# Softplus of a selective-scan block: the second pass over the PSUM bank moved from ScalarE to VectorE, with new schedule tables and the routed layer's bias as a VectorE add

## The chip, the cores and the metric

One NeuronCore of one Trainium2 chip runs the whole kernel in one launch. The metric is the device time of an execution in microseconds; a kernel's time is the median of its runs. Four engines compute side by side, each with its own instruction stream: TensorE (PE in the profile, its weight loads PEld), VectorE (DVE), ScalarE (ACT) and GpSimd (POOL). SyncE (SP) issues most DMAs. Streams meet only through semaphores.

## The reference, cut to what matters

Input `x` is 4 x 2048 x 256, float32. `x = x + LN(mamba(LN(x)))`, then `x = x + LN(ffn(LN(x)))`, all layer norms over the last axis.

```python
# mamba: 512 inner channels, 16 states, 4 conv taps
xr, z = split(x @ in_proj_w.T)
xc = silu(causal_conv(xr) + conv_b)
dt_in, B, C = split(xc @ x_proj_w.T)
dt = softplus(dt_in @ dt_proj_w.T + dt_proj_b)
h[t] = exp(dt[t] * A) * h[t-1] + dt[t] * B[t] * xc[t]      # per channel and state
y[t] = sum over states of h[t] * C[t];  out = ((y + xc * D) * silu(z)) @ out_proj_w.T
# ffn: the position alone picks one of 8 experts
idx = argmax(position_code @ sign(tile_sigs).T)
out[b, s] = W[idx[s]] @ x[b, s] + b[idx[s]]
```

## The kernel before, in words

**The scan stage.** The 4 x 2048 tokens are 16 chunks of 512. A chunk `c` is 64 units: state `g` (16 of them) by channel block `d` (4 blocks of 128 partitions), unit `n = 4 g + d`. For each unit ScalarE makes `dA = exp(dt * A)` (`decay`, L734; 7 buffers, so that it can run a few units ahead of the scans) and one of four scaled tiles `v` of the next state (`scale_u`, L746); TensorE transposes `v` into one of two PSUM banks `bx` (L958); VectorE scans (L1184) into `hb`. After the four scans of a state GpSimd saves the last column (L566, not in the last chunk of a batch, so not in chunks 3, 7, 11 and 15) and multiplies the state's `hb` by `C` (L573, called hc below); TensorE adds the product into `y` (`sum_states`, L974). TensorE takes these sums 11 units late (`LAG`): at unit `n` it takes unit `n - 11`, so the sums of state 14 come at unit 3 of the next chunk. TensorE works strictly in order: while it waits for a sum it transposes nothing.

**The jobs beside the units.** The projections, convolution, softplus, gate and output of the neighbouring chunks are jobs (T, X, C, K, XP, BT, D, U, Y, O, Z), placed by hand-filled tables: `PIECES` says at which unit TensorE fills one of the two banks `turn`, `DVE_OUT` and `ACT_OUT` at which unit VectorE and ScalarE read it, `STATS`, `APPLY` and `AGGR_AT` place the layer norms, `SUM_LATE` the first sums of a chunk, `POOL_AT` GpSimd's other work by state, `SP_EXP` and `SP_LOG` the two long passes of the softplus on ScalarE. `CYCLE` is the order in which the jobs take the two banks; a fill waits until the bank's last reader is done.

**The softplus.** It is max(a, 0) + ln(1 + exp(-|a|)) with a = bank + bias. Job D of a block fills a bank (L919); VectorE writes max(a, 0) into `dt` (L1164), then ScalarE reads the same bank and writes |a| into `spt` (L697); the bank is free when both are done. At unit 29 ScalarE takes Exp of -`spt` over all four blocks (L721), at unit 35 Ln (L725, with a table load before it and one for the next Exp behind it, L734). GpSimd adds the log to `dt` (L531, job log) and multiplies by `xc` (L537, job u); the chain ends in job U, which gives the next chunk its `uT`.

**The end and the routed layer.** After the scans the last chunk is finished (L1314 to L1345). Then the 2048 positions are sorted by expert into 23 tiles of 128 positions by 4 batches, in a loop over six buffers. Per tile `k`: GpSimd gathers tile `k + 4` (L647), scatters tile `k` in four DMAs (L656, after VectorE's residual add) and copies the row numbers of tile `k + 5` (L642), which the next gather waits for. VectorE: `o_invert` of `k - 1` (L1389, L1391), `g_stat` of `k + 2` (L1375), its moments (L1382, L1384), the output's statistics (L1402), the residual add of `k - 1` (L1413). ScalarE: roots (L825, L843), norms (L831), evacuations (L838), the output norm out of PSUM (`o_apply`, L849). TensorE: transposes (L1082), per half tile one matmul of a row of ones with the bias (L1094) and four with the expert's weights (L1098); the expert number is read into a register (L1089).

Lines that say what the rows below need:

```python
# TensorE, in the loop over units n of chunk c (L1020 to L1030)
turn_v(c, n)
if n < LAG and c:
    sum_states(c - 1, UNITS - LAG + n)
...
if n > max(SUM_LATE):
    sum_states(c, n - LAG)
# turn_v: the bank of a unit is free when the scan two units before it is done
wait(pe, scan_done, unit - 1)
# sum_states
if d == 0:
    pe.wait_ge(hc_done, G * c + g + 1)
```

Of the kernel before, what the change touches and what calls it, by code (L numbers as in the profile page):

```python
# [87 lines left out]
POOL_AT = {"x1_0": 1, "x1_1": 4, "halo": 7, "log_0": 9, "log_1": 9, "u_0": 10, "u_1": 11, "root": 12, "scale": 13,  # L90
           "weight": 13, "bias": 14}
# [1408 lines left out]
```

## Time and profile before

| | us |
|---|---|
| median of 3 runs | 2007.0 (2006.72 to 2008.46) |
| the profiled execution | 2004.51 |
| its span, first to last instruction | 2002.7 |
| opening, to the first scan | 0 to 69.4 |
| 16 chunks of scans | 69.4 to 1768.6 |
| the last chunk's end, the first gathers | 1768.6 to about 1800 |
| routed layer, 23 tiles | about 1800 to 2002.7 |

The profiled execution is one program run; its durations make up the prediction's terms. The span is 1.8 us shorter than that execution's time. A row of the windows view gives an engine's busy time in a stretch; a row of the timeline a start, a duration and the instruction; a row of the waits view who waited for whom.

### The profile page before, as it was taken

Reading aid. Unit: us, or ns where it says so; the run is one execution under the profiler, and the core shown is the slowest. Engines: PE = TensorE matmul, PEld = TensorE weight load, DVE = VectorE, ACT = ScalarE, POOL = GpSimd, SP = SyncE. Lnnn points to the kernel's source line nnn. Section 1 sums busy time; section 2 is a strip of 40 time slices with the busy share of each in tenths; the row PEclk is TensorE's granted clock in tenths of the full one; section 3 lists DMA queues with packets and bytes.
Section 4 is the critical chain, followed back from the end, with each engine's and each line's share of the span. In section 5 each row is a group of like instructions: output and inputs, shape, how many; then the busy total and the mean of one; then the engine's idle time right before and its main releaser. Section 6 shows DMA issues by size and latency. Waiting matters only on the chain. (4 is left out here: it accounts for less than half of the span.)

```text
span 2002.7 us, 33722 instructions
## 1 busy us (share of the span) xinstructions
PE 1892.9 (95%) x11880; PEld 1443.3 (72%) x11881; DVE 1751.0 (87%) x2521; ACT 1761.5 (88%) x2880; POOL 1678.4 (84%) x945
## 2 busy tenths in 40 slices
PE   7889999999999999999999999999999998958996
PEld 4567778787777777777778787777777777745654
DVE  5888999999989999999999999989899998866675
ACT  2998999999999999999999999999999998846665
POOL 0598797989898998989898989898998989773766
PEclk9999999999999999999999999999999999988999
DMA  2111111121112111021212111211121110322231
GB/s 75 58 49 43 49 39 42 48 68 45 65 48 67 47 59 57 30 86 33 80 38 75 38 65 43 70 48 65 48 65 37 40 62 32 127 69 68 96 103 50
DMA packets 75844, 116.52 MB, mean 58 GB/s; under 512 B 12901, under 2 KB 38001, under 8 KB 75393
## 3 DMA queue, kind: packets, MB, share of 16 engines
q1 hardware_dynamic: 67442, 97.61, 15.6%
q0 software_dynamic: 8240, 16.81, 2.6%
q8 instruction: 94, 1.54, 0.3%
q14 instruction: 68, 0.56, 0.1%
HBM read 100.72 MB, written 20.99 MB: 61 GB/s over the span
## 5 line engine op out<-in xcount | busy, mean ns | idle before, releaser
L573 POOL TENSOR_TENSOR hb<-hb,cc 128x2048 f32<-128x2048 f32 x255 | 1161.1, 4556 | 57.6 <-DVE hb L1184 37.0
L1184 DVE TENSOR_TENSOR_SCAN hb<-dA,state,bx 128x512 f32<-128x512 f32 x768 | 946.8, 1265 | 68.4 <-PE bx L958 66.5
L734 ACT ACTIVATE dA<-dt,neg_a 128x512 f32<-128x512 f32 x1024 | 732.3, 715 | 40.7 <-DVE hb L1184 37.7
L746 ACT ACTIVATE v<-uT,bT 128x512 f32<-128x512 f32 x1020 | 726.5, 712 | 0.0
L958 PEld LDWEIGHTS bx<-params,v 128*128 128x128 f32 x4096 | 479.7, 141 | 291.3 <-issue 152.9
L958 PE MATMUL bx<-params,v 128*128 128x128 f32 x4096 | 622.1, 276 | 37.5 <-ACT v L746 20.2
L974 PE MATMUL y<-params,hb 128*128 128x128 f32 x4080 | 591.6, 274 | 7.7 <-POOL hb L573 7.6
L974 PEld LDWEIGHTS y<-params,hb 128*128 128x128 f32 x4080 | 475.6, 142 | 10.4 <-POOL hb L573 9.7
L1184 DVE TENSOR_TENSOR_SCAN hb<-dA,bx 128x512 f32<-128x512 f32 x256 | 301.2, 1207 | 39.0 <-PE bx L958 38.3
L907 PE MATMUL turn<-xr,conv_diag 128*128 128x512 f32 x384 | 187.0, 598 | 3.7 <-DVE xc L1139 3.7
L656 POOL DMA_INDIRECT out<-dt,row x92 | 92.4, 1005 | 59.9 <-DVE dt L1413 34.7
L902 PE MATMUL turn<-xnT,w_in 128*128 128x512 f32 x256 | 128.6, 612 | 0.9 <-DVE xnT L1151 0.9
L926 PE MATMUL turn<-xnT,w_in 128*128 128x512 f32 x256 | 128.5, 594 | 0.0
L938 PE MATMUL turn<-w_out,yg 128*128 128x256 f32 x480 | 123.5, 380 | 0.0
L566 POOL COPY state<-hb 128x4 f32<-128x4 f32 x192 | 36.5, 190 | 101.7 <-DVE hb L1184 100.5
L907 PEld LDWEIGHTS turn<-xr,conv_diag 128*128 128x128 f32 x384 | 63.9, 192 | 39.2 <-issue 33.9
L938 PEld LDWEIGHTS turn<-w_out,yg 128*128 128x128 f32 x480 | 81.8, 190 | 6.1
L691 ACT ACTIVATE xc<-turn,cb_half 128x512 f32<-128x512 f32 x64 | 43.7, 682 | 38.8 <-DVE turn L1134 37.8
L537 POOL TENSOR_TENSOR spt<-dt,xc 128x512 f32<-128x512 f32 x60 | 75.6, 1284 | 0.0
L531 POOL TENSOR_TENSOR dt<-dt,spt 128x512 f32<-128x512 f32 x60 | 74.7, 1282 | 0.0
L965 PE MATMUL y<-skip_diag,xc 128*128 128x128 f32 x512 | 68.0, 276 | 0.0
L965 PEld LDWEIGHTS y<-skip_diag,xc 128*128 128x128 f32 x512 | 62.2, 192 | 0.5 <-DVE yg L1173 0.3
(171 smaller groups left out, 2118.5 us busy)
## 6 DMA issues: line engine op xcount, KB each, us to landing
cc<-c_scratch SPq DMA_DIRECT2D x256, 256.0 KB, 3.2
xf<-in_x SPq DMA_DIRECT2D x17, 512.0 KB, 3.6
xb<-in_x SPq DMA_DIRECT2D x15, 512.0 KB, 4.8
x_rows<-ob SPq DMA_DIRECT2D x15, 512.0 KB, 3.2
xc<-in_ffn_w SPq DMA_DIRECT2D x1, 2048.0 KB
out<-dt,row POOLq DMA_INDIRECT x92, 2.4
w_in<-in_in_w SPq DMA_DIRECT2D x1, 1024.0 KB, 6.9
w_out<-in_out_w SPq DMA_DIRECT2D x1, 512.0 KB, 5.6
```

Of the source, the lines that this page charges most:

```text
L573: nc.gpsimd.tensor_tensor(hb[:, g % HB], hb[:, g % HB], cc[:, j % NCC:j % NCC + 1, :].broadcast_to([P, ND, T]), ALU.mult).then_inc(hc_done, 1)
L656: nc.gpsimd.indirect_dma_start(out=out_rows, out_offset=bass.IndirectOffsetOnAxis(ap=row[i][:], axis=0), in_=go[i % 3][:, DM * b:DM * (b + ...
L734: nc.scalar.activation(dA[:, unit % NDA, :], dt[c % 2][:, d, :], ACT.Exp, scale=neg_a[:, d, g:g + 1]).then_inc(da_done, 1)
L746: nc.scalar.activation(v[j % NV][:, m, :], uT[:, m, :], ACT.Copy, scale=bT[k % 2][:, m, s:s + 1]).then_inc(v_done, 1)
L902: last = nc.tensor.matmul(dst[:], w_in[:, i, P * d:P * (d + 1)], xnT[k % NX][:, i, :], start=(i == 0), stop=end)
L907: last = nc.tensor.matmul(dst[:], conv_diag[:, d, i, :], xr[:, d, i + 1:i + 1 + T], start=(i == 0), stop=end)
L926: last = nc.tensor.matmul(dst[:], w_in[:, i, col:col + P], xnT[k % NX][:, i, :], start=(i == 0), stop=end)
L938: nc.tensor.matmul(o, yg[:, b, P * m:P * (m + 1)], w_out[:, b, :], start=(b == 0), stop=False)
L958: last = nc.tensor.transpose(bx[unit % 2][:, P * m:P * (m + 1)], v[j % NV][:, m, P * d:P * (d + 1)], eye[:])
L965: last = nc.tensor.matmul(y[m][:, P * d:P * (d + 1)], xc[c % 2][:, d, P * m:P * (m + 1)], skip_diag[:, d, :], start=(d == 0), stop=False)
L974: last = nc.tensor.matmul(y[m][:, P * d:P * (d + 1)], hb[:, g % HB, d, P * m:P * (m + 1)], eye[:], start=False, stop=(n == UNITS - 1), is_ ...
L1184: nc.vector.tensor_tensor_scan(hb[:, g % HB, n % ND, :], dA[:, unit % NDA, :], bx[unit % 2][:], state[:, n:n + 1] if c % PER else 0.0, ALU ...
```

## The change

Softplus: VectorE, after max(a, 0), runs a second instruction on the bank, `spt = bank - 2 max(a, 0)`, which is -|a| less the bias; the bank is free after it. ScalarE drops the four |a| passes and the Exp over four blocks; it now takes Exp by blocks, out of `spt` and with the bias. All tables are new. Routed layer: the bias is loaded to all 128 partitions (a broadcast DMA in place of one row); TensorE's two bias matmuls per tile go; VectorE adds the bias while it moves a half tile out of PSUM into `go` (`o_bias`), takes the statistics from there, and ScalarE normalizes `go` in place; VectorE reads the expert number into a register; GpSimd copies the row numbers after two of the four scatters and not after all.

```diff
-CYCLE = [..., "D0", "D1", "D2", "D3", "Y3", ..., "X2", "U2", "X3", "U3"]
+CYCLE = [..., "D0", "D1", "D2", "Y3", "D3", ..., "X2", "U2", "U3", "X3"]
 PIECES = {
-    1: [("C1", 0, 1), ("C1", 1, 1), ("C1", 2, 1)], 4: [("C2", 0, 1)], 6: [("C2", 1, 1)], 8: [("C2", 2, 1)],
...
-    23: [("BT", 0, 1), ("D0", 0, 1), ("D1", 0, 1)], 26: [("D2", 0, 1), ("D3", 0, 1)], 28: [("Y3", 0, -1)],
...
-    37: [("O1", 1, -1), ("O1", 2, -1)], 38: [("O1", 3, -1), ("T0", 0, 2)], 39: [("T1", 0, 2), ("Z0", 0, 0)],
...
-    55: [("U1", 0, 1), ("X2", 0, 2)], 57: [("X2", 1, 2)], 59: [("U2", 0, 1), ("X3", 0, 2), ("X3", 1, 2)],
-    60: [("U3", 0, 1)], 62: [("C0", 0, 2), ("C0", 1, 2)], 63: [("C0", 2, 2)]}
+    1: [("C1", 0, 1)], 2: [("C1", 1, 1)], 5: [("C1", 2, 1)], 6: [("C2", 0, 1)], 8: [("C2", 1, 1)], 10: [("C2", 2, 1)],
...
+    24: [("BT", 0, 1), ("D0", 0, 1), ("D1", 0, 1)], 25: [("D2", 0, 1)], 26: [("Y3", 0, -1)],
+    27: [("D3", 0, 1), ("O0", 0, -1)], 28: [("O0", 1, -1), ("O0", 2, -1)], 30: [("O0", 3, -1)], 31: [("O1", 0, -1)],
+    32: [("O1", 1, -1), ("O1", 2, -1)], 35: [("O1", 3, -1)], 36: [("T0", 0, 2), ("T1", 0, 2)],
...
+    54: [("U0", 0, 1)], 55: [("U1", 0, 1)], 56: [("X2", 0, 2)], 57: [("X2", 1, 2), ("U2", 0, 1)], 58: [("U3", 0, 1)],
+    59: [("X3", 0, 2)], 60: [("X3", 1, 2)], 61: [("C0", 0, 2)], 62: [("C0", 1, 2)], 63: [("C0", 2, 2)]}
 SUM_LATE = {
-    14: (0, 1), 15: (2,), 16: (3, 4, 5), 17: (6, 7, 8), 18: (9,), 20: (10,), 23: (11,), 25: (12, 13, 14),
-    28: (15, 16, 17)}
+    14: (0,), 15: (1, 2), 16: (3,), 17: (4, 5, 6, 7), 18: (8, 9), 20: (10,), 24: (11, 12, 13), 25: (14,), 26: (15,),
+    27: (16, 17), 29: (18, 19), 31: (20,), 33: (21,), 34: (22, 23)}
 DVE_OUT = {
-    0: [("K0", 1)], 2: [("C0", 1), ("K1", 1)], 5: [("C1", 1)], 9: [("K2", 1)], 14: [("K3", 1)],
-    15: [("C2", 1), ("C3", 1)], 16: [("Y0", -1)], 18: [("Y1", -1)], 21: [("Y2", -1)], 22: [("XP", 1)],
-    23: [("BT", 1)], 24: [("D0", 1), ("D1", 1)], 27: [("D2", 1), ("D3", 1)], 29: [("Y3", -1)], 39: [("T0", 2)],
...
+    0: [("K0", 1)], 3: [("C0", 1)], 6: [("K1", 1)], 9: [("C1", 1)], 10: [("K2", 1)], 13: [("C2", 1)], 15: [("K3", 1)],
+    16: [("Y0", -1), ("C3", 1)], 19: [("Y1", -1)], 21: [("Y2", -1)], 24: [("XP", 1)],
+    25: [("BT", 1), ("D0", 1), ("D1", 1)], 26: [("D2", 1), ("Y3", -1)], 28: [("D3", 1)], 37: [("T0", 2)],
...
 ACT_OUT = {
-    ... 26: [("D0", 1), ("D1", 1)], 29: [("D2", 1), ("D3", 1)], 35: [("O0", -1)], 37: [("O1", -1)], ...
+    ... 26: [("D0", 1), ("D1", 1)], 29: [("D2", 1)], 30: [("D3", 1)], 35: [("O0", -1), ("O1", -1)], ...
 STATS = {
-    32: [(2, 1)], 34: [(2, 3)], 36: [(2, 0), (2, 2)], 39: [(1, 1), (1, 3)], ...
+    21: [(2, 2)], 32: [(2, 1), (2, 0)], 34: [(2, 3)], 38: [(1, 3)], 39: [(1, 1)], ...
-POOL_AT = {"x1_0": 1, "x1_1": 4, "halo": 7, "log_0": 9, "log_1": 9, "u_0": 10, "u_1": 11, "root": 12, "scale": 13,
+POOL_AT = {"x1_0": 2, "x1_1": 5, "halo": 10, "log_0": 8, "log_1": 9, "u_0": 9, "u_1": 9, "root": 11, "scale": 13,
            "weight": 13, "bias": 14}
-AGGR_AT, SP_EXP, SP_LOG = 51, 29, 35
+AGGR_AT, SP_LOG = 48, 34
 # SyncE, last chunk
-                        sp.dma_start(b_ffn, ffn_b).then_inc(wf_loaded, 16)
+                        sp.dma_start(b_ffn, ffn_b.broadcast_to([P, NE, DM])).then_inc(bf_loaded, 16)
 # GpSimd, routed tile
-                scatter(k, i)
+                pool.wait_ge(o_done, k + 1)
+                pool.sem_inc(scatter_due, 1)
+                scatter(k, i, range(0, 2))
                 if after > GATHER_AHEAD:
                     ahead = i + GATHER_AHEAD + 1
                     set_row(k + GATHER_AHEAD + 1, turn_of + ahead // GB, ahead % GB)
+                scatter(k, i, range(2, BATCH))
 # ScalarE, leave
                 elif what == "D":
-                    wait(act, filled["U"], NT * k)
-                    act.wait_ge(d_relu, count(job, k))
-                    nc.scalar.activation(spt[:, d, :], src[:], ACT.Abs, bias=dtb[:, d:d + 1]).then_inc(d_abs, 1)
+                    act.wait_ge(d_neg, count(job, k))
+                    nc.scalar.activation(spt[:, d, :], spt[:, d, :], ACT.Exp, bias=dtb[:, d:d + 1]).then_inc(sp_exp, 1)
-            def softplus_exp(k):
-                act.wait_ge(d_abs, ND * (k + 1))
-                nc.scalar.activation(spt[:], spt[:], ACT.Exp, scale=-1.0).then_inc(sp_exp, 1)
 # ScalarE, o_apply
-                wait(act, scattered[(i - 3) % GB], 16 * BATCH * (turn_of + (i >= 3)))
...
-                                         po[i % 2][b // 2][:, DM * (b % 2):DM * (b % 2 + 1)], ACT.Identity,
+                    nc.scalar.activation(go[i % 3][:, DM * b:DM * (b + 1)], go[i % 3][:, DM * b:DM * (b + 1)], ACT.Identity,
 # TensorE, routed tile
-                wait(pe, o_normed, BATCH * (k - 1))
+                wait(pe, biased, 2 * (k - 1))
-                    nc.tensor.matmul(both, ones_row, b_ffn[:, bass.ds(e, 1), :].broadcast_to([1, 2, DM]), start=True,
-                                     stop=False)
 # VectorE, leave, job D, behind max(a, 0)
+                    wait(dve, filled["U"], NT * k)
+                    dve.wait_ge(d_relu, count(job, k))
+                    nc.vector.scalar_tensor_tensor(spt[:, d, :], dt[k % 2][:, d, :], -2.0, src[:], ALU.mult,
+                                                   ALU.add).then_inc(d_neg, 1)
 # VectorE, routed layer
+            def o_bias(k, turn_of, i, pair, e):
+                dve.wait_ge(g_mult, 2 * k + pair + 1)
+                wait(dve, scattered[(i - 3) % GB], 16 * BATCH * (turn_of + (i >= 3)))
+                nc.vector.tensor_tensor(by_batch(go[i % 3])[:, 2 * pair:2 * pair + 2, :],
+                                        po[i % 2][pair][:, :].rearrange("p (b o) -> p b o", b=2),
+                                        b_ffn[:, bass.ds(e, 1), :].broadcast_to([P, 2, DM]), ALU.add).then_inc(biased, 1)
             def tile(k, turn_of, i, before, after):
+                e = dve.value_load(tile_exp[0:1, bass.ds(k, 1)], min_val=0, max_val=NE - 1)
                 if before > 0:
                     o_invert(k - 1)
                 if after > 1:
                     g_stat(k + 2, turn_of + (i + 2) // GB, (i + 2) % GB)
                     g_aggregate(k + 2)
+                o_bias(k, turn_of, i, 0, e)
                 o_stat(k, i, 0)
                 o_stat(k, i, 1)
...
                     add_x1(k - 1, (i - 1) % GB)
+                o_bias(k, turn_of, i, 1, e)
                 o_stat(k, i, 2)
```

## Rows read from the trace of the kernel before

**Rows 1.** The page: busy time and share of the span by engine.

```profile
PE 1892.9 (95%) x11880; PEld 1443.3 (72%) x11881; DVE 1751.0 (87%) x2521; ACT 1761.5 (88%) x2880; POOL 1678.4 (84%) x945
```

**Rows 2.** Windows of chunk 9: stretch, length, busy PE, PEld, DVE, ACT, POOL.

```profile
1039.25:1084.37 45.12, 45.12 (x311) 35.15 (x310) 44.46 (x48) 42.71 (x69) 38.51 (x19) 1.00 0.21 68
1084.37:1146.08 61.71, 60.55 (x394) 47.07 (x392) 55.83 (x74) 59.48 (x96) 59.16 (x36) 1.00 0.15 47
```

**Rows 3.** Waits in the first stretch, 1039.25 to 1084.4: total us, times, longest.

```profile
POOL state L566 <- DVE hb L1184: 5.9, 4, 2.5
...
ACT dA L734 <- DVE hb L1184: 1.8, 5, 0.4
```

**Rows 4.** Waits in the second stretch, 1084.4 to 1146.1.

```profile
DVE hb L1184 <- PE bx L958: 4.4, 6, 1.2
...
PEld bx L958 <- ACT v L746: 1.7, 2, 1.5
```

**Rows 5.** Timeline of GpSimd in the second stretch: start, us, instruction, idle before.

```profile
1084.34 0.19 POOL L566 COPY state<-hb 128x4 f32<-128x4 f32 x1 [0.32 <-DVE hb L1184]
1084.60 4.56 POOL L573 TENSOR_TENSOR hb<-hb,cc 128x2048 f32<-128x2048 f32 x1
1090.55 0.19 POOL L566 COPY state<-hb 128x4 f32<-128x4 f32 x1 [1.39 <-DVE hb L1184]
...
1139.50 4.55 POOL L573 TENSOR_TENSOR hb<-hb,cc 128x2048 f32<-128x2048 f32 x1
```

**Rows 6.** Timeline of all engines where that multiply ends.

```profile
1143.63 3.62 DVE L1184 TENSOR_TENSOR_SCAN hb<-dA,state,bx 128x512 f32<-128x512 f32 x3
...
1144.11 0.66 PE L974 MATMUL y<-params,hb 128*128 128x128 f32 x4
```

**Rows 7.** Lines by form, VectorE: count, busy us, mean ns, idle before.

```profile
L1145 DVE SCALAR_TENSOR_TENSOR zs<-zs,turn 128x512 f32<-128x512 f32 x64 | 42.5, 663 | 0.0
L1168 DVE TENSOR_TENSOR yg<-turn,zs 128x512 f32<-128x512 f32 x60 | 40.3, 672 | 4.7 <-PE turn L923 4.7
```

**Rows 8.** Timeline of VectorE in the first stretch: a job K, two jobs C, the statistics.

```profile
1045.60 0.73 DVE L1134 SCALAR_TENSOR_TENSOR turn<-xr,params,turn 128x512 f32<-128x512 f32 x1
...
1056.45 1.26 DVE L1139 SCALAR_TENSOR_TENSOR xc<-turn,xc 128x512 f32<-128x512 f32 x2
...
1084.19 0.40 DVE L1120 BATCH_NORM_STATS2 stats<-ob 128x6 f32<-128x256 f32 x1
```

**Rows 9.** Lines by form, ScalarE: the softplus passes and a decay.

```profile
L734 ACT ACTIVATE dA<-dt,neg_a 128x512 f32<-128x512 f32 x1024 | 732.3, 715 | 40.7 <-DVE hb L1184 37.7 <-DVE v L1288 1.3 <-DVE dt L1280 1.3
...
L697 ACT ACTIVATE spt<-turn,params 128x512 f32<-128x512 f32 x60 | 37.3, 669 | 0.0
...
L721 ACT ACTIVATE spt<-spt 128x2048 f32<-128x2048 f32 x16 | 30.7, 1918 | 0.5
```

**Rows 10.** Window of six routed tiles: columns as in rows 2, then granted clock.

```profile
1904.83:1952.52 47.69, 44.56 (x168) 28.80 (x168) 34.13 (x140) 31.93 (x73) 32.77 (x37) 0.93 0.34 106
```

**Rows 11.** Waits by engine in twelve routed tiles, 1857.14 to 1952.52.

```profile
DVE stats L1375 <- DMA hb<-x_rows,row: 14.6, 12, 2.3
...
DVE mv L1382 <- DVE stats L1402: 2.2, 12, 0.2
...
DVE stats L1402 <- PE y L1098: 1.8, 3, 0.7
DVE stats L1402 <- PE turn L1098: 1.1, 1, 1.1
...
POOL hb L647 <- POOL row L642: 10.7, 13, 0.8
```

**Rows 12.** The line L1089: the expert number read on TensorE's sequencer (ns).

```profile
L1089 PEldq TENSOR_LOAD <-tile_exp x23: 298/306/497, 1806.0 to 1977.5; - x23
```

**Rows 13.** Timeline of TensorE: the expert's matmuls of one half tile, twice.

```profile
1842.47 3.68 PE L1098 MATMUL y<-xc,xnT 128*128 x8
...
1848.00 1.99 PE L1098 MATMUL y<-xc,xnT 128*128 x8
```

More of the change, by code:

```diff
@@ L36 @@
 AX = mybir.AxisListType
-CYCLE = ["C0", "C1", "C2", "C3", "Y0", "Y1", "Y2", "XP", "BT", "D0", "D1", "D2", "D3", "Y3", "O0", "O1", "T0", "T1",
-         "Z0", "Z1", "Z2", "X0", "Z3", "X1", "U0", "U1", "X2", "U2", "X3", "U3"]
+CYCLE = ["C0", "C1", "C2", "C3", "Y0", "Y1", "Y2", "XP", "BT", "D0", "D1", "D2", "Y3", "D3", "O0", "O1", "T0", "T1",
+         "Z0", "Z1", "Z2", "X0", "Z3", "X1", "U0", "U1", "X2", "U2", "U3", "X3"]
 NTURN = 2
 PIECES = {
[10 rows of a table removed]
[10 rows of a table added]
 N_PIECES = {"T": 1, "X": 2, "C": 3, "P": 4, "B": 1, "D": 1, "Y": 1, "O": 4, "Z": 2, "U": 1}
@@ L295, in sandwich @@
         t_out, x_out, c_read, xc_done = [sem(n) for n in ("t_out", "x_out", "c_read", "xc_done")]
-        xp_out, bt_out, d_relu, d_abs = [sem(n) for n in ("xp_out", "bt_out", "d_relu", "d_abs")]
+        xp_out, bt_out, d_relu, d_neg = [sem(n) for n in ("xp_out", "bt_out", "d_relu", "d_neg")]
         gated, o_out, z_tanh, z_done, u_out = [sem(n) for n in ("gated", "o_out", "z_tanh", "z_done", "u_out")]
@@ L328, in sandwich @@
         wf_loaded = sem("wf_loaded")
-        ones_set = sem("ones_set")
+        bf_loaded = sem("bf_loaded")
         row_set = sem("row_set")
@@ L345, in sandwich @@
         g_mult = sem("g_mult")
+        biased = sem("biased")
         o_stats = sem("o_stats")
@@ L650, in gather, with scatter @@
                     bounds_check=last_row, oob_is_err=False).then_inc(gathered[i], 16)
-            def scatter(k, i):
-                pool.wait_ge(o_done, k + 1)
-                pool.sem_inc(scatter_due, 1)
-                for b in range(BATCH):
+            def scatter(k, i, batches):
+                for b in batches:
                     nc.gpsimd.indirect_dma_start(
@@ L685, in leave @@
                 src = bank(job, k)
-                act.wait_ge(tapped if what == "C" else filled[what], count(job, k))
+                if what != "D":
+                    act.wait_ge(tapped if what == "C" else filled[what], count(job, k))
                 if what == "C":
@@ L786, in _ @@
                             apply(i, m, k)
-                    if n == SP_EXP and c + 1 < NCH:
-                        softplus_exp(c + 1)
                     if n == SP_LOG and c + 1 < NCH:
@@ L863, in tile @@
                     o_root(k - 1)
-                    o_apply(k - 1, turn_of - (i == 0), (i - 1) % GB)
+                    o_apply(k - 1, (i - 1) % GB)
                 if after > 1:
@@ L873, in _ @@
             o_root(NTILE - 1)
-            o_apply(NTILE - 1, (NTILE - 1) // GB, (NTILE - 1) % GB)
+            o_apply(NTILE - 1, (NTILE - 1) % GB)
         @block.tensor
@@ L885, in left_by @@
                 for left in {"T": [t_out], "X": [x_out], "C": [xc_done], "P": [xp_out], "B": [bt_out],
-                             "D": [d_relu, d_abs], "Y": [gated], "O": [o_out], "Z": [z_done], "U": [u_out]}[kind(of)]:
+                             "D": [d_neg], "Y": [gated], "O": [o_out], "Z": [z_done], "U": [u_out]}[kind(of)]:
                     pe.wait_ge(left, n)
@@ L1072, in _ @@
             end_project(3)
-            pe.wait_ge(wf_loaded, 32)
-            pe.wait_ge(ones_set, 1)
+            pe.wait_ge(wf_loaded, 16)
             def transposes(k, i):
@@ L1098, in tile @@
                             last = nc.tensor.matmul(both[:, b % 2, :], gT[i % 2][:, h, P * b:P * (b + 1)],
-                                                    w_ffn[:, bass.ds(e, 1), h, :], start=False,
-                                                    stop=(b % 2 == 1 and h == NM - 1))
+                                                    w_ffn[:, bass.ds(e, 1), h, :], start=(h == 0),
+                                                    stop=(h == NM - 1))
                     last.then_inc(g_mult, 1)
@@ L1366, in _ @@
             end_invert2(NT - 1)
-            dve.wait_ge(end_x1, NT)
-            nc.vector.memset(ones_row, 1.0).then_inc(ones_set, 1)
+            dve.wait_ge(bf_loaded, 16)
             def g_stat(k, turn_of, i):
```

22 lines of the change are left out of this document (9 added, 13 removed), and 17 rows, old and new, of tables (ACT_OUT, DVE_OUT, PIECES).

## The prediction

> **What bounds the kernel now.** The page comes first [rows 1]: four engines are busy 84 to 95% of the span, so the averages choose no bound, and the stages have to be taken apart. The loop of scans lasts 1699 of the 2003 us, so I cut one chunk of it by windows, at the ends of two scans [rows 2]: from the scan of unit 4 to that of unit 31 (stretch A, 45.12 us), and from there to unit 4 of the next chunk (stretch B, 61.71 us). A cycle is 106.83 us.
>
> In A, VectorE is busy 44.46 of 45.12 us: only 0.66 is idle. The waits agree [rows 3]: GpSimd waits 5.9 us and ScalarE 1.8 us, both for VectorE's scans. What VectorE gets more of in A, the cycle pays; what ScalarE loses there buys nothing.
>
> In B, VectorE is idle 61.71 - 55.83 = 5.9 us [rows 2], 4.4 of it for TensorE's transposes `bx` [rows 4]. GpSimd's own timeline says what stands behind that [rows 5]: it finishes state 7's multiply at 1089.16, waits 1.39 us for state 8's scans, and from 1090.55 works without a gap worth the name until state 14's multiply ends at 1144.05 (in all of B it is idle 61.71 - 59.16 = 2.55 us, that wait included). TensorE takes state 14's sums at unit 3 of the next chunk, in strict order ahead of the next transposes, and starts them at 1144.11, 0.06 us after that end [rows 6]. So B is as long as GpSimd's line from scan 31 to state 14, plus the way back to a scan.
>
> The routed layer is a loop over tiles, 47.69 / 6 = 7.95 us each [rows 10]. VectorE waits 14.6 us in twelve tiles for the gathers, GpSimd's gathers 10.7 us in thirteen for the copied row numbers [rows 11]: a ring of gather, statistics, residual add, scatter, row copy and the next gather sets the pace.
>
> **ScalarE's part of the softplus.** Per chunk four |a| passes of 0.669 us and one Exp of 1.918 go, and four Exps over a block come, 0.715 each by the nearest row, a decay of the same shape [rows 9]: 4 x 0.715 - 4 x 0.669 - 1.918 = -1.7 us. It is costed at nothing: in A ScalarE waits for VectorE anyway, and Ln at unit 34 keeps its place ahead of GpSimd's logs.
>
> **VectorE's second instruction.** 60 in the loop, four per softplus, all at units 25 to 28, so all in A. Two inputs, one from the bank, into SBUF: the nearest form takes 663 ns [rows 7]. It reads what the instruction just ahead of it wrote, so a wait stands between them. From below, back-to-back jobs C of the same form, two in 1.26 us [rows 8], leave 1.26 - 0.67 = 0.59; from above, 0.66 plus the 0.18 that VectorE waits for its own statistics [rows 11] plus the 0.06 of a released wait [rows 6], 0.9. I take 0.73, nearest to the 0.663 of a lone instruction: 4 x 0.73 = +2.9 us per chunk (2.4 to 3.6). Queued behind it are the scans, and behind these GpSimd's multiplies.
> By the Trainium skill (VectorE: DVE Perf Modes, The DRAIN you can't avoid) a semaphore between VectorE operations costs nothing beyond the flush of the pipeline. By that the instruction costs 0.66, and the sum below is 4 us less; [rows 11] show 0.18 behind a short one.
>
> **The new tables.** Job K of block 1 moves from unit 2 (in B) to unit 6 (in A): 0.73 [rows 8]. One pass of statistics moves from behind scan 31 to unit 21: 0.40 [rows 8]. VectorE's idle 0.66 in A goes at most: there is more queued work to cover it. A = 45.12 + 2.9 + 0.73 + 0.40 - 0.66 = 48.5 us (47.8 to 49.9, each term at its end).
> For B, GpSimd's logs move ahead by a state, into the place of the 1.39 us wait, and the halo copy comes into it, 0.2 by a copy's row [rows 5]. From scan 31's end to state 14's end it took 1144.05 - 1084.37 = 59.7 us; now 59.7 - 1.39 + 0.2 = 58.5. From that end to the end of scan 4 took 2.03 us [rows 2, 6]; at least the sums (0.66) and a transpose as long as half of it must fit in, 1.0. So B is 59.5 to 60.5. VectorE gives the same from its side: 55.83 - 0.73 - 0.40 = 54.7 us of work and up to the same 5.9 of waits, 60.6. I take 59.9. The cycle is 48.5 + 59.9 = 108.4, +1.6 us. Twelve chunks have that. In chunks 3, 7 and 11 GpSimd has no state to save, eight copies of some 0.26 less in its line [rows 5], and less of B is its own: I take +0.6. The loop: 12 x 1.6 + 3 x 0.6 = **+21 us** (at the low ends of A and B 107.3 a cycle, 15 x 0.5 = +7; at the high ends 110.4, 15 x 3.6 = +54).
>
> **The opening.** The first chunk's softplus has nothing beside it: four second instructions in series where ScalarE's passes ran alongside, and one Exp of a block at the end for an |a| and the long Exp: 2.9 + 0.715 - 0.669 - 1.918 = **+1.0 us** [rows 8, 9].
>
> **The bias's load** becomes 128 rows of 8 KB, 1 MB, 10 us at the 106 GB/s of [rows 10], issued in the last chunk; the 31 us of the last chunk's end alone cover that. Costed at nothing; without the cover up to 10 us on a row of the convolution or the first tile.
>
> **The routed layer.** Of a tile's 7.95 us VectorE waits 14.6 / 12 = 1.22 for the gather and (1.8 + 1.1) / 12 = 0.24 for TensorE [rows 11]; 6.49 is work and its own small waits. It gains two adds out of a bank, 0.67 each [rows 7], each followed by statistics that need it, 0.13 of wait (0 to 0.18, [rows 11]): +1.6. The expert number, read on VectorE, took TensorE's sequencer 0.306 us [rows 12]; part of it passes while the engine works, so half, 0.15 (0 to 0.5). New: 6.49 + 1.6 + 0.15 = 8.24 us: VectorE becomes the bound. About 17 of the 23 tiles run in this steady state: 17 x 0.29 = **+5 us**. The row copy between the scatters takes some of the 10.7 / 13 = 0.82 us off the ring, while `o_bias` puts 0.8 into it: the ring stays near 8, not the bound. TensorE loses the bias matmuls, which VectorE hardly waited for: nothing. The first tile gains by that, the last tiles, where VectorE is alone on the chain, lose; I set these against each other. Bounds: -5 (VectorE's waits cover all, the row copy's gain kept) to +17.
>
> **The sum.** 2004.5 + 21 + 1.0 + 5 = 2031.5 us for the profiled execution; the median of the runs shown stands 2.5 above it: **2034 us**. Its own range, not all ends at once, is 2014 to 2050.
>
> **The rivals.**
> *B stays 61.7* (0.12): VectorE's waits for the transposes are held by ScalarE's `v` as well (1.7 us at the weight load, [rows 4]), and GpSimd's 1.2 us gained come back as a wait. Cycle 48.5 + 61.7, +3.4 x 15 = +51, with the rest 2064. For it: ScalarE is busy 59.48 of 61.71 [rows 2]; against: TensorE started right on GpSimd's end [rows 6].
> *TensorE's clock in the routed layer* (0.07): TensorE fills its gaps with the bias now (44.56 busy of 47.69) and is granted 0.93 [rows 10]; without it, it idles more. A half tile took 1.99 us at 2.4 GHz and 3.68 at 1.2 GHz [rows 13]. At the lower level a tile is 2 x 3.68 and some half of the remaining 44.56 / 6 - 2 x 1.99 = 3.4, 9.1 us, past VectorE's 8.24: 17 x 1.15 = +20 in place of +5, 2049. Against: the half tiles remain.
> The Trainium skill (TensorE: Matmul & The Clock Gate, Part 1: The HAM clock gate) says that idleness returns the engine to half its rate, which is the rule by which this rival would come; [rows 13] show both rates in the trace.
> *No change* (0.12): the second instruction costs 0.59, B is 59.5 and the routed layer's adds hide under the gather's waits, all the low ends together: 2004.5 + 7 + 1 - 5 + 2.5 = 2010, inside 4 us of before.
> *Faster* (0.13): what paces B is not GpSimd but the clump of ScalarE's long softplus passes in A's last units and TensorE's waits for `v` that follow it. With these gone VectorE's 5.9 us of waits shrink to about 1.7, the row of `v` alone [rows 4]: B = 54.7 + 1.7 = 56.4, cycle 104.9, -1.9 x 15 = -29, and with +6 of the rest 1984. It decides where B falls under 106.83 - 48.5 = 58.3, for which GpSimd would have to end state 14 before 57.3. Against: its unbroken 53.5 us and the 4.8 of state 7 ahead of it [rows 5].
>
> **How the numbers follow.** Forecast 0.56, the rivals as given. A measurement of this kernel can tell about 0.2%, 4 us, from no change. Faster by more: 0.13. Within: 0.12. Slower by more: 0.56 + 0.12 + 0.07 = 0.75. The range leaves out the faster case and the far end of the first rival: 2005 to 2060.
>
> **What would show it.** Right: 60 second instructions of 0.66 to 0.73 us, A near 48.5 and B near 60 us; TensorE's sum of state 14 still within 0.1 us of GpSimd's multiply; GpSimd's wait in A above 8; routed tiles of 8.2 us with VectorE gapless and its wait for the gathers near nothing. Wrong: B under 58.3, or A longer by less than 2; a routed tile above 9 at a granted clock well under 0.93, or one under 7.9.

## The result, and the profile after

The changed kernel takes 2064.0 us (median, 2060.8 to 2070.6) where the kernel before took 2006.9 beside it: ratio 1.0288 (95% interval 1.0261 to 1.0314), slower by 57 us. The forecast was 2034 us, range 2005 to 2060: the direction held, the size was half of it, and the time lies outside the range. The profiled execution is the longest of the four, 2070.6 us.

The page of the changed kernel, busy time by engine:

```profile
PE 1884.5 (91%) x11788; PEld 1445.9 (70%) x11789; DVE 1833.0 (89%) x2631; ACT 1748.0 (84%) x2864; POOL 1669.5 (81%) x945
```

Against [rows 1], VectorE has 82 us more, TensorE 8 less, and 66 us of span have come on. Windows of the changed kernel: chunk 5, stretches A and B, then A in three parts (units 4 to 24, 24 to 29, 29 to 31); then chunk 9, A, and its units 24 to 29. Columns as in [rows 2], granted clock third from the end.

```profile
628.93:678.48 49.55, 49.55 (x327) 37.88 (x326) 48.29 (x54) 42.34 (x69) 38.88 (x17) 1.00 0.21 64
678.48:738.26 59.78, 57.09 (x377) 44.26 (x376) 55.15 (x72) 58.05 (x93) 58.55 (x37) 1.00 0.15 45
628.93:661.68 32.75, 32.75 (x227) 25.26 (x226) 32.49 (x35) 30.10 (x50) 29.65 (x14) 1.00 0.07 24
661.68:674.75 13.07, 13.07 (x76) 9.20 (x75) 12.09 (x16) 8.51 (x14) 5.59 (x3) 1.00 0.54 166
674.75:678.48 3.73, 3.73 (x29) 3.43 (x27) 3.70 (x5) 3.72 (x7) 3.65 (x1) 1.00 0.29 67
...
1065.45:1118.18 52.73, 52.73 (x327) 40.29 (x326) 48.80 (x54) 42.81 (x69) 38.91 (x17) 0.94 0.22 66
...
1098.21:1114.07 15.86, 15.86 (x72) 11.22 (x71) 12.45 (x16) 9.69 (x16) 8.84 (x3) 0.78 0.51 153
```

Three things are to be seen. First, B is 59.78 us, as forecast (59.9), and A 49.55 (forecast 48.5): a cycle of 109.33 in place of 106.83. Second, all that A gained lies in units 24 to 29. There they take 13.07 us; in chunk 9 of the kernel before they took 7.77:

```profile
1072.89:1080.66 7.77, 7.77 (x59) 6.30 (x57) 7.77 (x9) 7.74 (x12) 5.19 (x3) 1.00 0.11 38
```

VectorE has 16 instructions there for 9, and TensorE 76 records for 59. Third, in chunk 9 the same units take 15.86 us at a mean granted clock of 0.78: for part of them TensorE is granted 1.2 GHz instead of 2.4. I call such a part a spell. In it the two records of one fill for job D last 1.86 us where they last 1.12 in chunk 5. In this execution five chunks (1, 2, 9, 10 and 11) have such a spell and an A of 51.1 to 52.7 us. Timelines of TensorE, fills for jobs D in chunk 9 and in chunk 5:

```profile
1101.92 1.86 PE L912 MATMUL turn<-dbl,w_dt 16*128 16x512 f32 x2
...
665.40 1.12 PE L912 MATMUL turn<-dbl,w_dt 16*128 16x512 f32 x2
```

What TensorE does in A and B, by the line of the output projections (windows of that line alone: length, then its busy PE and records), before (chunk 9) and after (chunk 5):

```profile
1039.15:1084.28 45.13, 2.06 (x8) 1.36 (x8) 1.00 0.21 69
1084.28:1145.99 61.71, 6.17 (x24) 4.09 (x24) 1.00 0.15 46
```

```profile
628.93:678.48 49.55, 5.25 (x20) 3.41 (x20) 1.00 0.21 64
678.48:738.26 59.78, 3.09 (x12) 2.05 (x12) 1.00 0.15 45
```

The new tables carry 12 records, 3.2 us, from B into A. With the other jobs it is 16 records into A (x311 to x327) and 17 out of B. I had read the tables for VectorE's and GpSimd's jobs alone.

The routed layer after: windows of six tiles, and of the one tile across the turn of VectorE's loop (the branch back after tile 11); the timeline of VectorE at that turn; and the source view of VectorE's register read (sequencer instructions, ns min/median/max).

```profile
1972.46:2023.75 51.29, 36.88 (x146) 29.19 (x145) 42.05 (x151) 33.37 (x73) 31.40 (x37) 0.80 0.27 83
1959.01:1972.46 13.45, 5.24 (x22) 4.24 (x23) 7.01 (x26) 5.61 (x13) 5.21 (x6) 0.75 0.28 96
```

```profile
1960.24 0.17 DVE L1378 TENSOR_SCALAR mv<-mv 128x4 f32<-128x4 f32 x1
1965.95 0.18 DVE L1383 RECIPROCAL rstd<-state 128x4 f32<-128x4 f32 x1 [5.54 <-issue]
```

```profile
L1422 DVEq TENSOR_LOAD <-tile_exp x23: 301/358/570, 1854.3 to 2048.3; - x23
L1422 DVEq FUSED_REGOPS  x23: 190/190/211, 1854.9 to 2048.6; - x23
```

A tile takes 51.29 / 6 = 8.55 us (7.95 in [rows 10], forecast 8.24), and the tile across the turn 13.45: there VectorE stands still for 5.54 us, and the timeline shows nothing that it waits for.

### The profile page after: what moved, and what is told of

Same layout as the page of the kernel before. It is cut to its first block and busy times, and to the rows that moved or that the text cites. A ratio compares the mean times of both kernels' runs of the same rounds, so it can differ in the third digit from the quotient of the medians.

```text
span 2068.7 us, 33750 instructions
## 1 busy us (share of the span) xinstructions
PE 1884.5 (91%) x11788; PEld 1445.9 (70%) x11789; DVE 1833.0 (89%) x2631; ACT 1748.0 (84%) x2864; POOL 1669.5 (81%) x945
## 5 line engine op out<-in xcount | busy, mean ns | idle before, releaser
L951 PE MATMUL bx<-params,v 128*128 128x128 f32 x4096 | 628.5, 278 | 48.5 <-DVE hb L1179 27.2
L900 PE MATMUL turn<-xr,conv_diag 128*128 128x512 f32 x384 | 195.5, 602 | 3.7 <-DVE xc L1129 3.7
L699 ACT ACTIVATE spt<-spt,params 128x512 f32<-128x512 f32 x64 | 45.8, 716 | 56.4 <-DVE spt L1159 56.3
L1088 PE MATMUL turn<-xc,xnT 128*128 x176 | 58.1, 488 | 35.0 <-ACT xnT L833 35.0
```

The costliest lines, as they stand in the source:

```text
L900: last = nc.tensor.matmul(dst[:], conv_diag[:, d, i, :], xr[:, d, i + 1:i + 1 + T], start=(i == 0), stop=end)
L951: last = nc.tensor.transpose(bx[unit % 2][:, P * m:P * (m + 1)], v[j % NV][:, m, P * d:P * (d + 1)], eye[:])
```

## The experiments

Times are medians; the kernel before took 2005.5 to 2007.8 beside them. "A" and "B" are those of one chunk, from windows, and of one without a spell in A, but where a text says otherwise.

**Which half of the change.** e1 has the loop of the change (tables and softplus) and the old routed layer; e2 the old loop and the new routed layer.

```diff
 e1: the change without its routed-layer hunks
 e2: the change without CYCLE .. AGGR_AT and without the softplus hunks
```

> The changed loop (tables and softplus), the routed layer as before. Theory (loop and routed layer add up: the loop's stretch A pays VectorE's second instructions and spells of TensorE's lower clock, B gives 2 us per chunk back, and the routed layer loses 18 us by itself): the loop and opening cost +38 to +48, so 2045 to 2055 us, and the 23 routed tiles keep 7.9 to 8.0 us each. Rival (the loss of the routed layer comes from the state the loop leaves behind, clock or caches): tiles stay at 8.4 us and the time is near 2060.

> The changed routed layer, the loop as before. Theory (VectorE is the ring: two adds, the register read in front of the reciprocal, and two stalls where its loop of six tiles turns): tiles of 8.4 to 8.5 us, +13 to +18, so 2020 to 2025 us; loop cycles of 106.8 us as before. Rival (as predicted before the run, 8.24 us a tile and no stalls): +5, 2012 us. Rival (TensorE's lower clock sets the tile): tiles above 8.5 that vary with the granted clock.

e1: 2046.9 us, 1.0211 (1.0187 to 1.0234), +40; A 49.56, B 59.76. e2: 2022.4 us, 1.0081 (1.0063 to 1.0099), +16, with tiles of 8.56 us and 13.96 at the turn. Together +56 of the 57: the halves add up, and the turn's stall comes again.

**Which half of the loop.** e3 has the new tables with ScalarE's old softplus, e4 the new softplus with the old tables.

```diff
 e3: -AGGR_AT, SP_LOG = 48, 34
     +AGGR_AT, SP_EXP, SP_LOG = 48, 31, 34
     -26: [("D0", 1), ("D1", 1)], 29: [("D2", 1)], 30: [("D3", 1)],
     +25: [("D0", 1), ("D1", 1)], 28: [("D2", 1)], 29: [("D3", 1)],
 e4: the softplus hunks alone
```

> The new tables with the old softplus (ScalarE's absolute value passes one unit earlier than the new tables have the Exps, the long Exp at unit 31, Ln at 34), the routed layer as before. Theory (the second instructions are the loss, the tables move 1.1 us of work into A and take 2 us out of B): A 46.2 to 46.8, B 59.7 to 60.5, cycle 106.0 to 107.0, so 1996 to 2009 us, and no low clock at units 24 to 28. Rival (the tables themselves cost the time, by the bank's turns and TensorE's order at units 24 to 28): cycle above 108, 2025 us or more.

> The new softplus under the old tables, the routed layer as before. Theory (A is VectorE's; what ScalarE saves is worth nothing): A 45.1 + 4 x 0.79 = 48.3, B 61.7 as before, cycle 110.0, 15 x 3.2 + 1 to 3 for the opening, 2056 to 2060 us. Rival (ScalarE's relief shortens B by itself, with no help of the tables): B under 60.5, cycle under 108.8, below 2040 us.

Window A of e3, chunk 5, and of e4, chunk 1, the only one of its chunks 1 to 14 without a spell:

```profile
632.09:682.67 50.58, 49.48 (x327) 37.90 (x326) 46.24 (x50) 43.77 (x70) 38.85 (x17) 1.00 0.22 65
```

```profile
190.40:238.71 48.31, 45.77 (x311) 35.14 (x310) 47.23 (x52) 43.03 (x70) 34.54 (x16) 1.00 0.14 40
```

e4 came out as its theory said in A and B, and 3 us above its time: 2063.0 us, 1.0276 (1.0258 to 1.0294), A 48.31, B 61.75 (chunk 5). VectorE's second instruction, put into the old tables, costs its full 3.2 us a chunk, and ScalarE's relief gives nothing. Most of e4's spells cost nothing either: in chunk 5, at 0.82 in units 24 to 29, A is 48.30, since VectorE holds these units. e3 refuted the theory: 2071.9 us, 1.0329 (1.0312 to 1.0346). Without the second instructions the new tables have a *longer* A, 50.58, in which VectorE is idle for 4.3 us. Something other than VectorE's work lengthens A under the new tables; spells, in ten of its chunks 1 to 14, add to its time. e3 also shows whose gain the shorter B is: 59.92 with the old softplus, so it is the tables'.

**What paces the loop before.** e5 takes work from VectorE and GpSimd, e9 gives work to TensorE alone.

```diff
 e5: -nc.vector.tensor_scalar(dt, src, dtb, 0.0, ALU.add, ALU.max)
     -nc.scalar.activation(spt, src, ACT.Abs, bias=dtb)
     +nc.scalar.activation(spt, src, ACT.Exp, bias=dtb)
     -nc.scalar.activation(spt, spt, ACT.Exp, scale=-1.0)
     -nc.scalar.activation(spt, spt, ACT.Ln, bias=1.0)
     +nc.scalar.activation(dt, spt, ACT.Ln, bias=1.0)
     -nc.gpsimd.tensor_tensor(dt, dt, spt, ALU.add)
 e9: +for again in range(2):
          for d in range(ND):
              nc.tensor.matmul(y[m], xc, skip_diag, ...)
```

> The loop and tables before, with ln(1 + exp(a)) without the split into max(a, 0) and a rest: VectorE's four passes over the bank, ScalarE's absolute values and the long Exp, and GpSimd's four additions of the log are left out; ScalarE takes Exp by blocks out of the bank and writes Ln into dt. Theory (A is as long as VectorE's work, B as long as GpSimd's line): A 45.1 - 4 x 0.73 = 42.2 to 43, B 61.7 - 4 x 1.27 = 56.6, or 57.5 where VectorE's 55.8 us and its waits are next; cycle 99 to 101, 15 x -6 to -7.5, so 1895 to 1920 us. Rival (the banks' turns and TensorE's order pace the cycle, the two engines' work only fills it): cycle above 104, 1965 us or more.

> The kernel before, with TensorE's skip matmuls (units 11 to 14, in A) done twice, the first time to no effect: 32 records of 0.111 us, 3.55 us of TensorE's time more per chunk, nothing more on any other engine. New theory (TensorE's work in its strict order paces both stretches before the change, and VectorE only keeps pace in A): A 45.1 + 3.55 = 48.6, 16 x 3.5 = +55, 2058 to 2064 us. Theory of the prediction (A is VectorE's; TensorE has the 2 us that its records leave free at their closest spacing): A 45.1 + 1.5 at most, +24, 2030 us or less.

Windows of chunk 9, A and B of e5, then A of e9:

```profile
1032.89:1077.70 44.81, 44.81 (x309) 35.02 (x308) 42.04 (x45) 42.30 (x70) 37.59 (x18) 1.00 0.25 67
1077.70:1139.67 61.97, 60.73 (x397) 47.35 (x396) 55.84 (x74) 58.15 (x93) 55.26 (x32) 1.00 0.16 48
```

```profile
1071.16:1119.80 48.64, 48.64 (x343) 38.75 (x342) 44.74 (x49) 42.92 (x69) 38.53 (x18) 1.00 0.22 64
```

This is where my reading of the profile fell. VectorE lost 2.4 us in A and GpSimd 3.8 in B, and A is 0.3 us shorter, B 0.3 longer: 1999.4 us, 0.9966 (0.9953 to 0.9978), where I expected 1895 to 1920. Most of the 6.8 us that it gains lies in the first chunk, whose cycle is 103.80 for 110.11, and not in the steady ones (106.78 for 106.83). e9 gave TensorE 32 records of 0.111 us in A, at units 11 to 14, and got all of it back as time: A +3.5, 2061.8 us, 1.0286 (1.0268 to 1.0304). So TensorE paces A of the kernel before where that work went in. VectorE, at 44.46 of 45.12, has no room for more work at units 24 to 29 either (e4): two engines are full in A, and taking work off VectorE is worth nothing. In B e5 shows only that GpSimd's line does not set the length; no run loads TensorE there, so that it paces B is argued and not shown. [Rows 2] had hinted at it: TensorE busy 45.12 of 45.12 us and 60.55 of 61.71. I had passed over it as the modelled ends of pipelined matmuls. Taken at the closest start-to-start distance that each kind of record has in the trace (0.109 us for the transposes and the sums, 0.429 for 512 columns), TensorE's records before come to 43.1 us in A and 59.7 in B; after, to 47.2 and 55.6. The 2 us that this leaves in A before were no room for e9's records.

**What paces A after the change.** Four edits of e1: VectorE relieved with the same reader of the bank (e13), TensorE loaded (e14), the moved projections put back, with the jobs T behind them (e15), and e13 with e15 (e17); e10 is e13 with ScalarE reading the bank. e10, e13 and e17 leave out max(a, 0), as e5 does.

```diff
 e13: -nc.vector.tensor_scalar(dt, src, ..., ALU.max)
      -nc.vector.scalar_tensor_tensor(spt, dt, -2.0, src, ...)
      +nc.vector.tensor_copy(spt, src)
      (Ln into dt and no log on GpSimd, as in e5)
 e14: +for again in range(2):                      (the skip matmuls, as in e9)
 e15: -27: [("D3", 0, 1), ("O0", 0, -1)], 28: [("O0", 1, -1), ("O0", 2, -1)], ...
      +27: [("D3", 0, 1)], 30: [("O0", 0, -1)], 31: [("O0", 1, -1)], ...
 e10: -nc.vector.tensor_copy(spt, src)             (against e13)
      +nc.scalar.activation(spt, src, ACT.Exp, bias=dtb)
```

> The new loop and the routed layer as before, with ln(1 + exp(a)) without the split: VectorE copies the bank into spt in one pass in place of its two (so the bank is still freed by VectorE, and as early), ScalarE's Exps by blocks stay, Ln goes into dt, GpSimd's log additions are left out. Theory (with the new tables A is TensorE's: 47.2 us of its work at the closest spacing, 4.1 more than before): A 48.7 to 49.4 in spite of 3 us less on VectorE, B 59 to 59.7, 2032 to 2045 us. Rival (A is VectorE's, as predicted): A 46.3 to 47, 2000 to 2012 us.

> The new loop with the routed layer as before, TensorE's skip matmuls done twice (3.55 us of TensorE in A, nothing on other engines). Theory (A is TensorE's after the change too): A 49.55 + 3.3 to 3.6, +50 to +57 on 2047, 2097 to 2104 us. Rival (A is VectorE's after the change; its 48.3 us leave TensorE slack): A 51 at most, 2070 us or less.

> The new loop with the routed layer as before, and the output projections (jobs O, with the transposed input T behind them) at their old units, so that 2.6 us of TensorE's work go back from A into B. Theory (that work, moved into A, is what lengthens it past VectorE's 48.3): A 48.3 to 48.7, B 60.3 to 61.5, cycle 108.7 to 109.8, 2038 to 2052 us. Rival (the jobs D's turns at units 24 to 28 lengthen A, not the projections): A 49.3 or more, B unchanged or longer.

> The new loop with both of the last edits: one pass of VectorE over the bank (direct softplus) and the output projections at their old units. Theory (in units 24 to 31 two limits lie side by side, VectorE's eight passes and TensorE's fills and projections; each edit alone left A at 49.5): A 46.8 to 47.9, B 63 to 65 as with the projections back alone. Rival (a third thing, the turns of the two banks, sets these units): A 49.3 or more.

> The new tables with ln(1 + exp(a)) without the split (as in the direct kernel before: no pass of VectorE over the bank, no log addition on GpSimd), the routed layer as before. New theory (the new tables moved about 4.1 us of TensorE's work out of B into A, 43.1 to 47.2 us at its closest spacing, and that is what lengthens A): A 48 to 49.5 although VectorE has 5.7 us less, B 57 to 58.5 since GpSimd's line is 5 us shorter, cycle 105.5 to 107.5, 1985 to 2012 us. Theory of the prediction (VectorE and GpSimd pace the stretches): A 43 to 45, B 55 to 57, cycle below 102, below 1935 us.

Windows of units 24 to 29 in e13, e15, e17 and e10 (13.07 in the changed kernel; e10's is chunk 14, the only one of chunks 0 to 14 without a spell), and A of e14:

```profile
1087.65:1100.23 12.58, 12.58 (x72) 8.85 (x71) 9.56 (x12) 9.16 (x16) 5.88 (x3) 1.00 0.59 177
```

```profile
675.12:688.18 13.06, 10.92 (x64) 6.99 (x62) 12.08 (x16) 8.50 (x14) 6.55 (x3) 1.00 0.58 177
```

```profile
787.72:798.78 11.06, 10.77 (x64) 7.00 (x62) 9.37 (x12) 7.64 (x13) 4.36 (x1) 1.00 0.65 194
```

```profile
1702.79:1718.05 15.26, 12.66 (x75) 9.23 (x74) 7.00 (x7) 9.06 (x14) 9.17 (x3) 1.00 0.48 143
```

```profile
640.56:693.54 52.98, 52.94 (x359) 41.47 (x358) 48.80 (x54) 42.54 (x69) 38.96 (x17) 1.00 0.20 62
```

| | A | B | median, us | ratio (interval) |
|---|---|---|---|---|
| e13 | 49.50 | 59.38 | 2035.4 | 1.0142 (1.0122 to 1.0163) |
| e14 | 52.98 | 59.76 | 2096.9 | 1.0441 (1.0421 to 1.0461) |
| e15 | 49.47 | 64.05 | 2109.3 | 1.0510 (1.0491 to 1.0529) |
| e17 | 47.47 | 66.35, with a spell | 2109.0 | 1.0506 (1.0484 to 1.0529) |
| e10 | 53.85, with a spell; 52.17 without | 59.39 | 2111.6 | 1.0536 (1.0518 to 1.0553) |

e13: VectorE is freed of 2.5 us in these units, they get 0.5 shorter, and TensorE, busy 12.58 of 12.58, holds them. e15: TensorE is freed of 2.1, and VectorE, 12.08 of 13.06, holds them; my theory for e15 expected A under 48.7 and fell. e17 relieves both, and A falls to 47.47, inside what its theory said (its B, 66.35 for 63 to 65, is not). So in units 24 to 29 two limits lie side by side, VectorE's eight passes and TensorE's fills with the projections, and A answers only to both; in units 11 to 15 TensorE alone holds (e14, +3.4 for 3.55).

e10 missed both of its theories. ScalarE reads the bank of D2 in its own order, behind decays that wait for scans; the scans wait for transposes, and these stand in TensorE's order behind the fill of D3, which waits for that bank. In chunk 5 D3's fill has 2.60 us of idle time for that. Units 24 to 29 take 15.26 us without a spell, and 16.93 to 19.88 with one (chunks 1 to 13), though VectorE is busy for only 7.0. In e3 ScalarE is the bank's last reader too. Under the new tables it is VectorE's own reading of the bank that keeps this ring short.

B does not follow GpSimd: its line is 4.1 us shorter in e10 and e13 (busy 54.42 for 58.55), and B 0.4. That is the 0.41 us by which TensorE waits for state 14 after the change, where GpSimd's multiply ends at 736.97:

```profile
732.42 4.55 POOL L573 TENSOR_TENSOR hb<-hb,cc 128x2048 f32<-128x2048 f32 x1
...
737.03 0.66 PE L967 MATMUL y<-params,hb 128*128 128x128 f32 x4 [0.41 <-POOL hb L573]
```

The place of the projections does set B: with them back (e15) it grows by 4.3. TensorE is then busy 2.7 us more, and ScalarE waits 3.9 us once for the fill of a job O, 5.5 in e17, where B is longer still with less work on GpSimd. How much of the 4.3 is TensorE's work and how much that order of jobs is not shown.

**TensorE's spells.** e18 moves two sums to just ahead of the fill of D2, where I took TensorE to wait for the bank.

```diff
 e18: -24: (11, 12, 13), 25: (14,), 26: (15,),
      +24: (11,), 25: (12, 13, 14), 26: (15,),
```

> The new loop with the routed layer as before, and two of TensorE's late sums (of units 12 and 13) moved from unit 24 to unit 25, in front of the fill D2 that waits for its bank: the same work, put where TensorE has nothing to do. Theory (the spells of the lower clock at units 24 to 27 come from that gap): spells in no or one chunk instead of three to five, A 49.2 to 49.7 in all chunks, 2035 to 2042 us. Rival (they come from the whole stretch, not from that gap): spells in three or more chunks, 2045 us or more.

2060.2 us, 1.0273 (1.0246 to 1.0301): spells in five chunks, and an A of 50.3 without one. The theory fell, and its premise with it: in the changed kernel that fill starts at 665.40, right behind four sums that start at 664.87, with no idle time of TensorE. e14, with the same units 24 to 29, had no spell there in chunks 1 to 14; e10, where TensorE does wait for the bank, has one in each of the chunks 0 to 13. What a spell costs is plain (up to 3.2 us of A in the changed loop); which chunk gets one stays open.

**The routed layer.** e6 takes VectorE's register read away (every tile gets expert 0's row of the bias), e16 puts it back with its result unused, e11 keeps it and moves it behind the four statistics, e7 gives TensorE its bias matmuls back as filler. e8 is the kernel before with the moved row copy alone, e12 is e5 with that.

```diff
 e6:  -e = dve.value_load(tile_exp[0:1, bass.ds(k, 1)], ...)
      -b_ffn[:, bass.ds(e, 1), :].broadcast_to([P, 2, DM])
      +b_ffn[:, 0:1, :].broadcast_to([P, 2, DM])
 e16: +dve.value_load(tile_exp[0:1, bass.ds(k, 1)], ...)      (against e6)
 e11:  g_stat(k + 2, ...)
      +e = dve.value_load(tile_exp[0:1, bass.ds(k, 1)], ...)
       g_aggregate(k + 2)
 e7:  +nc.tensor.matmul(both, b_ffn[0:1, 0, 0:P], b_ffn[0:1, bass.ds(e, 1), :]..., start=True, stop=True)
 e8:   scatter(k, i, range(0, 2)); set_row(...); scatter(k, i, range(2, BATCH))
```

> The loop before and the changed routed layer, with the bias of expert 0 for every tile, so that VectorE reads no expert number into a register. Theory (the read stands in front of the reciprocal and is not covered): 0.25 to 0.35 less a tile, 8.1 to 8.2 us, and the stall where VectorE's loop turns stays (it is not the read's): 2015 to 2019 us. Rival (the read hides behind the root it waits for anyway): tiles of 8.46, 2022 us. Rival (the read is what the stall hangs on): no tile above 9, 2009 to 2012 us.

> The loop before and the changed routed layer with expert 0's bias for every tile (as in the fixed row), but with VectorE's read of the expert number put back at its place, its result unused. Theory (the read costs a tile 0.45 by its place, and the stall at the turn comes with it): tiles of 8.35 to 8.5, a tile of 13 at the turn, 2019 to 2024 us. Rival (the addressing by a register, that is the extra instructions in the adds, brings the stall): 8.35 a tile without a stall, 2012 to 2017 us.

> The loop before and the changed routed layer, with VectorE's read of the expert number moved behind the issue of four statistics, so that it passes while they work. Theory (what the read costs is its place on VectorE's serial line, and the stall at the turn is the same line's fetch that the read's wait exposes): tiles of 7.9 to 8.05 us, no tile above 9, 2005 to 2010 us. Rival (the bias addressed by a register costs in itself, by the extra instructions and a longer loop body): tiles of 8.2 or more, a stall at the turn, 2013 to 2022 us.

> The loop before and the changed routed layer, with TensorE's two bias matmuls put back as filler whose result is overwritten. Theory (VectorE's ring sets the tile, TensorE's clock does not): tiles stay at 8.4 to 8.5 us though the granted clock rises, 2020 to 2025 us. Rival (the lower clock, for lack of the bias matmuls, is what the layer lost): tiles near 8.0, 2010 to 2014 us.

> The kernel before with one line of the change: GpSimd copies the row numbers after two of the four scatters. Theory (the ring before ran over that copy): the gather waits 0.5 to 0.8 us less on it, of which 0.3 to 0.7 a tile are gained before VectorE's own 6.5 us and waits are next: 1994 to 2002 us. Rival (the gather waits for a scatter to land or for GpSimd's own line, not for the copy): 2005 to 2008 us.

> The direct softplus under the old tables together with GpSimd's row copy after two of four scatters. Theory (the two gains lie in different stages and add): 2006.2 - 6.8 - 5.2 = 1994 us, 1991 to 1997. Rival (one takes the other's gain): 1997 us or more.

Windows of six tiles and of the tile across the turn: e16, then e11.

```profile
1919.46:1970.04 50.58, 33.29 (x147) 26.05 (x146) 41.66 (x151) 33.36 (x73) 31.33 (x36) 0.90 0.27 84
1910.57:1919.46 8.89, 5.11 (x22) 4.17 (x23) 7.02 (x26) 5.61 (x13) 5.22 (x6) 0.89 0.40 140
```

```profile
1918.30:1966.87 48.57, 32.48 (x148) 25.15 (x146) 41.82 (x151) 33.36 (x73) 31.32 (x37) 0.92 0.29 87
1905.16:1918.30 13.14, 5.23 (x22) 4.24 (x23) 7.01 (x26) 5.61 (x13) 5.23 (x6) 0.76 0.32 109
```

| | tile, us | at the turn | median, us | ratio (interval) |
|---|---|---|---|---|
| e2 | 8.56 | 13.96 | 2022.4 | 1.0081 (1.0063 to 1.0099) |
| e6, no read, fixed row | 7.93 | 8.26 | 2007.5 | 1.0003 (0.9994 to 1.0013) |
| e16, read unused, fixed row | 8.43 | 8.89 | 2016.1 | 1.0044 (1.0029 to 1.0058) |
| e11, read hidden, row by register | 8.10 | 13.14 | 2013.7 | 1.0037 (1.0023 to 1.0051) |
| e7, filler | 8.64 | 14.10 | 2026.0 | 1.0095 (1.0078 to 1.0111) |
| e8, row copy alone | 7.38 | 7.08 | 2000.9 | 0.9968 (0.9954 to 0.9982) |

The two adds, the statistics behind them and the moved row copy together cost nothing (e6). The read at its place costs 0.5 us a tile (e16 against e6), and hidden behind the statistics 0.17 at most (e11). The stall of 5 us hangs neither on the read (e16 reads and has no stall) nor on its place (e11 has moved the read and stalls): it comes with adds that are addressed by the register. That refutes my theories for e6, which kept the stall and a tile of 8.1 to 8.2, and for e16, and half of that for e11. The filler says nothing about TensorE's clock: TensorE is busy 48.14 of 51.86 us with it, but the granted clock is 0.88 where e2 without it has 0.87. What speaks against the clock is that e2 and the changed kernel have the same tile, 8.56 and 8.55 us, at 0.87 and 0.80, and that in neither does VectorE wait for TensorE in these six tiles.

e8 is faster than the kernel before, and e12 faster again: 1991.3 us, 0.9928 (0.9912 to 0.9945), the best of all; its two gains add. e12 gives up the guard that max(a, 0) is, so that a large a would overflow the exponential; e8 computes as before.

## Why the prediction missed, step by step

**The second instruction**: 0.688 us on average with 0.10 idle before it (6.2 us over 60), 0.79 against 0.73. Right. View of the lines by form:

```profile
L1159 DVE SCALAR_TENSOR_TENSOR spt<-dt,turn 128x512 f32<-128x512 f32 x60 | 41.3, 688 | 6.2
```

By the rule of the Trainium skill that I had weighed (VectorE: DVE Perf Modes, The DRAIN you can't avoid), the semaphore would cost nothing; this row has 0.10 us of idle time at it.

**A = 48.5.** VectorE's work there rose by 3.83 us, nearly the 4.03 of the sum. The failing term is "VectorE's idle 0.66 in A goes at most": it became 1.26. Of that 0.56 is a wait for TensorE's fill of D0, 0.4 stands ahead of the four second instructions, and the rest are waits for transposes. The tables' move of TensorE's work into A stands in the diff and was not in my sum; but it is not the whole reason, as e15, without the projections in A, is idle for 1.28 as well (48.19 of 49.47). (The low end of A is 48.0 by its own terms, not 47.8; nothing hangs on that.)

**B = 59.9** against 59.78 is the right number from a wrong step, so luck. "B is as long as GpSimd's line" is refuted by e5, e10 and e13. The sign that I named for it came true all the same: TensorE's sum of state 14 starts 0.06 us behind GpSimd's multiply. Two events that meet showed 0.4 us of waiting there, and not what sets the length of B. B shrank with the projections that left it (e15).

**The loop +21.** e1 shows +40: some 33 by cycles 2.2 us longer on average in the 15 chunks, where the sum had 1.6 and 0.6, and 7.8 by spells in three chunks of its profiled execution (A 52.5, 51.1 and 52.7), which the sum priced at nothing. The spells had a rival with a place, a price and a row, but in the wrong stage: the routed layer. The Trainium skill (TensorE: Matmul & The Clock Gate, Part 1: The HAM clock gate) says that an idle TensorE falls back to half rate. The loop's window at 0.78 shows the fall, but no idle TensorE with it: its records there are busy 15.86 of 15.86 us, and up to the first slow fill at 1101.92 they start at the same distances as in chunk 5, which has no spell. So the trace bears out the price and not the occasion.

**The opening +1.0** can't be told: the first scan starts at 69.4 us in the profile before, at 74.5 in that of e6, whose opening is the same, and at 72.8 after the change.

**The routed layer +5.** It is +16. "Part of it passes while the engine works, so half, 0.15" is the failing term: the read costs 0.5 us a tile, some 8.6 us in all (e16 against e6), as VectorE's sequencer has nothing under way when it comes. I had priced the load alone; the register operations behind it are 0.19 us more in the source view above. The stall at the turn, some 5 us, was in no case of mine. The terms for the adds were too dear by 0.16: 8.09 without the read, 7.93 in e6. That VectorE becomes the bound held: it no longer waits for the gathers in the six tiles shown.

**The sum.** +33, +7.8 and +16 make up the 57; forecast were +21, nothing and +5, with +1 for the opening. A, B and the cycle lie inside their stated bounds; the time left its range since the cycles (+33 of at most +54) and the routed layer (+16 of at most +17) both came out above their middle, and the loop's spells had no term.

**The rivals.** "B stays 61.7" gave 2064 us, the measured number, and did not happen. "Faster" and "no change" did not either: B is not under 58.3, and A is 4.4 longer. Of "TensorE's clock in the routed layer" one half came: without the bias matmuls the granted clock fell from 0.93 to 0.80 in six tiles. The tile that it predicted, 9.1 us set by TensorE, did not.

## What to carry to other kernels

An engine whose busy time is the length of the window is a candidate for the bound even where its ends are modelled: add its records up at their closest spacing before setting it aside, load it alone in a run, and count for every engine what new tables move between stretches. Where two engines are full in one stretch, as in A, adding to either cost all of it and relieving one was worth next to nothing; only a run that relieved both showed it. An instruction that starts right behind another engine's shows a wait, not a bound. VectorE's register read cost 0.50 us a tile where it had nothing under way, and at most 0.17 with four statistics issued ahead of it.
